# Letting a filler job wait for its bank inside an attention turn, and a lower filler line in the last phase

### Which function is being tuned?

```python
x = x + attn_a(layernorm(x), Wq, bq, Wk, bk, Wv, bv, Wo, bo, head_mask)   # 16 heads of 64
x = x + ffn(layernorm(x), base_w, base_b, lora_A, lora_B, router_w, router_b)
x = x + attn_b(layernorm(x), W_query, W_key, W_val, W_out)                # 16 heads of 64
x = x + ffn(layernorm(x), base_w, base_b, lora_A, lora_B, router_w, router_b)

# attention: softmax(q @ k.T / 8) @ v for each head, then the output projection
# ffn: x @ base_w.T + base_b
#      + 2 * sum over e of weight_e * (x @ lora_A[e] @ lora_B[e])
#      weight = softmax over the two largest of 8 router logits
```

### What does the change do?

Where the filler of a turn has target left but no bank, the scheduler used to end the turn's filler. Now it asks when the first candidate could start. If that is not later than `until`, the modelled end of the exponential that the second score must wait for plus 200 ns, the modelled clock of TensorE is moved there and filler is placed. Apart from that, the filler line of the last phase goes from 575 to 565 ns for each step. The arithmetic is untouched; only the order of the instructions differs.

```diff
-SIGNAL, SWITCH, EXP = 100, 100, 1010
+SIGNAL, SWITCH, EXP, WAITS = 100, 100, 1010, 200
...
-PACE = (415, 510, 590, 575)
+PACE = (415, 510, 590, 565)
...
-    def fill(self, target, proj, proj_target):
+    def fill(self, target, proj, proj_target, until):
...
                 now = self.clock["tensor"]
                 tiles, first = self.candidates(proj)
+                soon = min([t for t, _ in tiles] + ([first[0]] if first else []), default=now)
+                if now < soon <= until:
+                    now = self.clock["tensor"] = soon
+                    self.place_small()
+                    self.place_proj_small(proj)
+                    tiles, first = self.candidates(proj)
                 tiles = [(t, i) for t, i in tiles if t <= now]
...
-                s.fill(target, proj, made)
+                s.fill(target, proj, made, s.done.get(("exp", first - 1), 0) + WAITS)
```

### What does the profiler show before the change?

How to read it: one execution, slowest core, us unless ns; L and a number is a source line. 1 busy time by engine, 2 the same in 40 slices (tenths; PEclk the granted TensorE clock), 3 DMA queues, 4 the chain that set the end, 5 groups by cost and what they waited for, 6 DMA issues and landing times.

```text
span 2540.3 us, 118554 instructions; the slowest of 8 cores (2514.6 to 2540.3 us)
## 1 busy us (share of the span) xinstructions
PE 2420.0 (95%) x49968; PEld 1481.1 (58%) x49968; DVE 1431.7 (56%) x3311; ACT 2207.7 (87%) x2164; POOL 429.6 (17%) x518
## 2 busy tenths in 40 slices
PE   5999999998999999999999999999999999999977
PEld 3666666655565556666655666566656655666533
DVE  6556555443656555555665565665554544554556
ACT  6999999988999899999898889898999988899821
POOL 3000011001222221101221212120111101111233
PEclk9999999999999999999999999999999999999999
DMA  7222232033333334222333333342332232212574
GB/s 170 58 53 53 53 61 45 16 73 60 72 79 76 74 70 53 41 46 61 61 84 53 74 70 62 66 74 49 69 79 74 28 74 58 50 41 74 92 153 115
DMA packets 238730, 172.33 MB, mean 68 GB/s; under 512 B 203520, under 2 KB 203520, under 8 KB 238208
## 3 DMA queue, kind: packets, MB, share of 16 engines
q0 software_dynamic: 38800, 108.04, 17.1%
q1 hardware_dynamic: 198544, 56.69, 15.0%
q10 hardware_dynamic: 864, 0.03, 0.0%
HBM read 115.44 MB, written 33.55 MB: 59 GB/s over the span
## 4 chain that ended last, share of the span: by engine, by line
PE 84%; ACT 6%; issue 4%; DMA 3%; DVE 1%; DVEq 1%; SPq 0%; POOL 0%; ACTq 0%; POOLq 0%
PE psO L953 18%; PE psF L989 17%; PE psB L932 12%; PE psF L985 9%; PE psA L932 9%; PE psF L1015 8%; PE psF L1032 7%; ACT s_pbuf L1249 6%; PE psF L1038 1%; PE psF L1024 1%; DMA s_aoT<-s_tok 1%; DMA s_x2T<-s_xns 1%; DMA s_axwT<-s_axw 1%; DMA s_tok<-x 1%; DMA s_wset<-s_wset 0%
## 5 line engine op out<-in xcount | busy, mean ns | idle before, releaser
L1249 ACT ACTIVATE s_pbuf<-psB,s_negb 128x1024 bf16<-128x1024 f32 x1024 | 1144.0, 1117 | 191.4 <-PE psB L932 158.3
L1249 ACT ACTIVATE s_pbuf<-psA,s_negb 128x1024 bf16<-128x1024 f32 x1024 | 1138.6, 1112 | 18.1 <-PE psA L932 12.7
L989 PE MATMUL psF<-s_tok,s_wset 128*128 128x512 bf16 x1992 | 514.4, 382 | 1.6 <-ACT s_tok L1278 1.2
L953 PE MATMUL psO<-s_vaug,s_pbuf 64*128 64x65 bf16 x22528 | 471.1, 190 | 10.9 <-issue 8.3
L953 PEld LDWEIGHTS psO<-s_vaug,s_pbuf 64*128 64x128 bf16 x22528 | 449.3, 94 | 29.8 <-issue 14.4
L932 PE MATMUL psB<-s_qt,s_kt 64*128 64x256 bf16 x2816 | 277.4, 275 | 21.1 <-ACT s_pbuf L1249 19.5
L989 PEld LDWEIGHTS psF<-s_tok,s_wset 128*128 128x128 bf16 x1992 | 161.5, 98 | 224.5 <-issue 92.6
L932 PE MATMUL psA<-s_qt,s_kt 64*128 64x256 bf16 x2816 | 272.2, 270 | 7.0 <-issue 0.7
L985 PE MATMUL psF<-s_wset,s_tok 128*128 128x128 bf16 x4032 | 270.6, 220 | 5.2 <-issue 5.1
L985 PEld LDWEIGHTS psF<-s_wset,s_tok 128*128 128x128 bf16 x4032 | 228.8, 98 | 57.8 <-issue 53.7
L1127 DVE COPY s_osum<-psO 128x260 f32<-128x260 f32 x256 | 109.8, 429 | 252.8 <-PE psO L953 249.6
(11 more groups left out here) (219 smaller groups left out, 2451.3 us busy)
## 6 DMA issues: line engine op xcount, KB each, us to landing
s_xr<-x POOLq DMA_DIRECT2D x48, 512.0 KB, 5.2
mid<-s_xr POOLq DMA_DIRECT2D x32, 512.0 KB, 3.7
s_tok<-x SPq DMA_DIRECT2D x16, 512.0 KB, 18.7
s_xr<-mid POOLq DMA_DIRECT2D x16, 512.0 KB, 4.4
y<-s_xr POOLq DMA_DIRECT2D x16, 512.0 KB, 4.0
s_tok<-mid POOLq DMA_DIRECT2D x16, 512.0 KB, 8.0
y<-s_tok POOLq DMA_DIRECT2D x16, 512.0 KB, 3.6
s_wset<-wq_a POOLq DMA_DIRECT2D x16, 256.0 KB, 5.2
```

The lines of the kernel that those rows point to most:

```text
L953: mm = q.matmul(psO[:, r * 512 + a * 65:r * 512 + (a + 1) * 65], pbuf[64 * r:64 * r + 64, o:o + 128], vb[64 * r:64 * r + 64, v0 + hh * 65: ...
L989: mm = q.matmul(ps.rearrange("p (t j) -> p t j", t=4), ws[:, w0 + i * 128:w0 + (i + 1) * 128], xv[:, 4 * g:4 * g + 4, i, :], start=(i == 0 ...
L1249: q.activation(pbuf[:, (n % EXPS) * 1024:(n % EXPS + 1) * 1024], psS[n % 2][:, :], AF.Exp, bias=negb[:, c % 8:c % 8 + 1], scale=0.125).the ...
```

### How long did it take before?

| | |
|---|---|
| time, median of 3 runs | 2540.27 us |
| the profiled execution: its time | 2541.83 us |
| its span, slowest of 8 cores (core 3) | 2540.3 us |
| spans of the 8 cores | 2514.6 to 2540.3 us |
| mean granted clock of TensorE, core 3 | 0.992 |
| busy: TensorE matmul, ScalarE, VectorE | 2420.0 us (95%), 2207.7 us (87%), 1431.7 us (56%) |
| TensorE waits in front of a psB score for the exponential, 130 to 700 us | 4.3 us, 9 times |
| the same, 700 to 1250 us | 7.2 us, 12 times |
| the same, 1250 to 1830 us | 6.3 us, 13 times |
| the same, 1830 to 2425 us | 9.5 us, 16 times |
| TensorE busy from 2400 to 2540 us | 111.8 us |

### Faster or slower?

Change in run time: -0.5%.

| | before | after |
|---|---|---|
| time, median of 14 runs each, taken together | 2541.07 us | 2530.09 us |
| ratio of after to before, 95% interval | | 0.995 [0.9933, 0.9966] |
| span of the profiled execution, slowest core | 2540.3 us | 2525.3 us (core 3 in both) |
| mean granted clock of TensorE on it | 0.992 | 0.993 |
| TensorE busy | 2420.0 us | 2416.2 us |

What follows compares the result with a forecast made beforehand. The prediction took TensorE to bound the kernel, busy 95% of the span. Minus 7 us for caught stalls plus 1 us for the lower line made minus 6 us: 2534 us forecast, range 2519 to 2546 us.

Steps and rivals of the forecast that it cites:

- TensorE sets the pace and only idle time can be won: Where the change acts, TensorE is busy 95% of the span; moving filler pays only where TensorE stood idle, 27.2 us in all.
- Thirty stalls are caught: In front of psB scores, 30 of 50 stalls of 0.54 us are caught; others have no candidate or end too early.
- A caught stall yields 0.25 us, since the switch to filler and back eats the rest of its 0.54 us: At a psB score's stall, switch gaps and remaining bank wait leave 0.25 us of 0.54 us; minus 7 us over 30 stalls.
- The gap of 0.42 us in front of the score: Going over to filler and back to scores was said to leave gaps, up to 0.42 us in front of the score.
- The lower line moves 5 us of filler out of the last phase into the tail, which has idle time of its own, and costs 1 us: Last phase to tail: 10 ns x 512 steps, 5 us of filler, same work; tail idle time leaves a 1 us charge.
- The sum: Whole kernel: minus 7 us for caught stalls and 1 us charged for the lower line give minus 6 us.
- The way to the other side: Misplaced waits delay second scores, first-phase exponentials fall behind, 5 us land whole on the tail; time then about 2548 us.

### Why the prediction came out right in its time, and which steps missed

The main cause of the measured gain: turns that had little or no filler, because both banks were still taken, now wait for a bank and have it. With the bank wait alone, and nothing else of the change, the kernel took 2522.9 us against 2539.13 us, ratio 0.9929 [0.9909, 0.9949]. The lower line of the last phase gives nothing: with it alone the kernel took 2544.22 us, ratio 1.0017 [1.0005, 1.0029]. Together they measured 2530.09 against 2541.07 us, 0.995 [0.9933, 0.9966]. The forecast was 2534 us, range 2519 to 2546 us.

- *TensorE sets the pace and only idle time can be won.* Held in the main. Its busy time stayed (2420.0 and 2416.2 us on core 3) and its stalls in front of the psB score fell from 27.2 to 10.9 us. In a turn without filler, though, it is the two exponentials that set the pace.
- *Thirty stalls are caught.* Near. The booked stalls on core 3 fell from 50 to 24, and the turns without any filler from 35 to 10.
- *A caught stall yields 0.25 us, since the switch to filler and back eats the rest of its 0.54 us.* This step failed; the term was too small by a factor of about two. With the bank wait alone there are 23 fewer booked stalls in phases two to four (42 before, 19 after, medians of the cores) and 19 fewer empty turns, and these phases are 11.3 us shorter: 0.5 us for a stall, 0.6 us for an empty turn. The first phase lost its four empty turns and gained nothing (543.2 and 543.3 us). Emptying a turn costs more than catching one gives: with two turns of each pair of heads in phases two and three left without filler and the same work, the kernel took 2563.77 us, ratio 1.0107 [1.0088, 1.0125], and the two phases grew by 28.2 us, 0.74 us for each of the 38 added empty turns. A caught turn gives less, as the wait for the bank stays in it: 0.64 us in one that was looked at.

  The reasoning took the idle time that the profile books as the whole prize. But an empty turn costs twice. Its own second score stalls, and the next turn, which starts close behind the exponentials, has its first score wait too, 1.00 us behind the psB score in place of 0.72 us, hidden under value matmuls that the profile still shows as running. The Trainium skill, page "Perfetto Trace Analysis", section "Per-instruction lifecycle: what the profiler-reported window actually captures", says that a matmul's end in the profile is estimated from its size rather than seen. The trace agrees as far as it can: the 32 value matmuls of a turn have bars of 0.66 to 0.67 us whether the next score follows at 0.72 or at 1.00 us.

  The gap of 0.42 us in front of the score was also misread: it stands in the row of weight loads, and TensorE's own bars have no gap there, as the last filler matmul runs from 1855.62 to 1856.00 us and the score's weight load starts at 1855.92. Such gaps, 0.21 us behind the score and 0.42 us ahead of the next, stand around the filler of every ordinary turn, so they are no price that a caught turn pays alone. By the rule that comes out of these traces a turn lasts the larger of about 2.01 us (two exponentials; in a row of nine empty turns of the kernel before, 1.99 us each) and about 1.17 us plus its filler. It puts the waste of an empty turn at 0.84 us, an estimate that takes no account of a bank wait.
- *The lower line moves 5 us of filler out of the last phase into the tail, which has idle time of its own, and costs 1 us.* This failed as well, the other way. The sum does not book the 5 us that the last phase gains, so the 1 us can only be a net cost, and alone the line cost 1 to 7 us, about 4 in the middle. The tail grew by 10.0 us with the change and by 11.1 us with the line alone. 23 matmuls of 128x512 came into it, 5.0 us by the scheduler's 216 ns. On core 3 TensorE was 9.9 us busier, as more ran at the lower clock (granted 0.91 on the mean instead of 0.94), and its idle time grew by 2.5 us rather than shrink. With the line alone it was, by medians of the 8 cores, 6.5 us busier in the tail (97.2 against 90.7 us) and 5.1 us longer idle (32.3 against 27.2 us). The 9.6 us wait for a transpose in front of a feed-forward job is gone, but a 9.2 us wait for another transpose has come in its place. So the added work did not fall into the idle time. Why the idle time grew was not found out.
- *The sum.* Minus 7 for the wait stood against minus 18 measured (13 to 23), plus 1 for the line against plus 4 measured (1 to 7), and minus 6 for both against minus 11 between the medians. Two misses of opposite sign left the total 5 us from the forecast where the wait was 11 us from its term, and that is luck. The range did not need it: with the wait alone, at 2522.9 us, the time would still have lain between 2519 and 2546 us.
- *The way to the other side: exponentials of the first phase fall behind, and the 5 us land whole on the tail.* The first half was not seen: the first phase took 543.2 us before, 544.7 us with the whole change and 543.3 us with the wait alone. The second half came true and more, as the tail grew by 10.0 us, but the last phase gave more than that back.

What the line does in the last phase stays partly open. Alone it took 8.0 us from that phase, 5 of them moved filler. The other 3 us are not a matter of empty turns: in the last pair of heads nine in a row become five and two more further on, while elsewhere in the phase others are added, so the phase has 14 in place of 15. Only 2.2 of the 8.0 us fall in that pair (83.3 us before, 81.1 us with the line alone, medians of the cores). And the tail took 11 us for it.

### What carries over to other kernels?

When two engines alternate and one is paced by filler, count the turns without filler and price each by the period of the turns around it (here 2.01 us against 1.17 us plus filler), rather than by the idle time that the profile books in it; then take off what the wait for the bank will cost (here an empty turn is worth 0.84 us by the rule, each one added cost 0.74 us and each one removed gave 0.6 us). In this kernel work of a fixed amount was cheapest where it filled a floor that another engine sets, and dear in a tail that waits for DMA (5.0 us of matmuls lengthened it by 10 to 11 us); a line that moves work into the tail should be tried by itself, as its loss hides behind the gain of the change it comes with. And a fixed-order schedule should wait for a resource whenever the next instruction must wait as long anyway.

### What did the runs show of the hardware?

The granted clock of TensorE fell to its lower level (1.2 of 2.4 GHz), among other places, in the tail and, on some cores, in the last pair of heads. In the tail after the change TensorE stood idle for 9.17 us, waiting for a transpose, and the clock fell in that time (0.76 on the mean of it). Then came:

```profile
2465.79 1.07 PE L1030 MATMUL psB<-s_arw,s_wset 128*128 128x136 bf16 x8 [9.17 <-DMA s_wset<-s_wset]
2466.65 6.04 PE L1021 MATMUL psF<-s_wow,s_aoT 128*128 128x512 bf16 x16
2472.53 1.89 PE L1021 MATMUL psO<-s_wow,s_aoT 128*128 128x512 bf16 x8
```

Sixteen matmuls took 6.04 us, 0.38 us each, and the eight behind them 1.89 us, 0.24 us each; the granted clock was 0.54 from 2466 to 2472 us and 1.00 from 2472 to 2478 us. In the kernel with the bank wait alone the clock also fell on core 3 in the last pair of heads, behind turns without filler; three stretches (us, busy times, granted clock, DMA):

```profile
2304.00:2324.00 20.00, 16.19 (x450) 11.57 (x442) 4.90 (x11) 19.34 (x20) 3.67 (x7) 1.00 0.50 184
2324.30:2334.40 10.10, 7.76 (x161) 5.60 (x162) 1.46 (x4) 8.39 (x10) 0.00 (x0) 0.56 0.36 60
2334.50:2344.00 9.50, 9.50 (x146) 4.79 (x145) 5.11 (x11) 6.13 (x6) 0.82 (x2) 0.93 0.42 44
```

TensorE had been 81% busy by the profile for 20 us when the clock went down, some six turns into a row of nine without filler. The same nine empty turns stand in the kernel before, and there core 3 kept a granted clock of 1.00. But that is one core: in this pair of heads the clock fell on three of the eight cores of the kernel before, for up to 7 us in all, on seven with the bank wait alone, for up to 14 us, and on seven with the empty turns added, where the nine stand as well, again for up to 14 us. The pair took 83.3, 85.9 and 85.9 us, medians of the cores. So the kernel with the bank wait alone lost 2.6 us there, which is part of why its last phase gained only 2.1 us. Why the same row of empty turns meets the lower clock on some cores and not on others was not found out.
